# Spectral layer of a graph network: a loop over four groups of batches written out, with two groups' products side by side in each slot

**Profiler page.** The page is one execution under the profiler, slowest core; times in us unless marked ns, Lnnn a source line. Parts: engine busy times, 40 slices in busy tenths (PEclk is TensorE's granted clock), DMA queues, the critical chain, the costliest instruction groups (busy, mean ns, idle before and its releaser), DMA issues. The chain is left out here.

```text
span 6607.7 us, 109220 instructions
## 1 busy us (share of the span) xinstructions
PE 5302.0 (80%) x33047; PEld 3776.1 (57%) x33047; DVE 4521.4 (68%) x26831; ACT 2314.0 (35%) x7376; POOL 93.3 (1%) x128
## 2 busy tenths in 40 slices
PE   4666788888877759978999996997474689976999
PEld 4555566666666644445666664565252467744776
DVE  7888888888888873349999999886454333345333
ACT  2222222222222225528688986110020133311333
POOL 0000000000000000000000000000000000000000
PEclk9999999999999999979999998999787799986999
DMA  1000000000000000010000000000010000000000
GB/s 47 2 2 2 2 3 3 5 5 3 4 4 4 4 22 7 13 52 7 4 6 4 6 4 8 1 1 1 3 50 1 13 0 0 0 10 14 0 0 25
DMA packets 27826, 56.63 MB, mean 9 GB/s; under 512 B 6185, under 2 KB 16834, under 8 KB 25538
## 3 DMA queue, kind: packets, MB, share of 16 engines
q1 hardware_dynamic: 27330, 50.79, 2.2%
HBM read 38.20 MB, written 12.58 MB: 8 GB/s over the span
## 5 line engine op out<-in xcount | busy, mean ns | idle before, releaser
L2039 DVE SCALAR_TENSOR_TENSOR f_ACC<-f_yp,f_CG,f_ACC 128x128 f32<-128x128 f32 x1024 | 288.3, 344 | 461.7 <-DVEq L2037 461.7
L1984 PEld LDWEIGHTS f_yp<-f_W,f_hs 128*128 128x128 f32 x4096 | 490.1, 192 | 92.5 <-issue 91.8
L710 PE MATMUL h_small<-h_part,ones 128*128 128x2 f32 x1024 | 300.7, 363 | 294.6 <-DVE h_jd L579 198.6
L2015 ACT ACTIVATE f_hs<-f_hp,f_b 128x512 f32<-128x512 f32 x512 | 347.6, 685 | 539.9 <-ACTq L2014 539.9
L1918 PE MATMUL f_hp<-f_rows,f_W 128*128 128x512 f32 x1024 | 530.9, 601 | 5.1 <-ACT U L1928 2.9
L655 ACT ACTIVATE h_VW<-h_v,h_s 128x8 f32<-128x8 f32 (+3 forms) x512 | 154.8, 302 | 1082.5 <-DVE h_s L417 1082.5
L1054 ACT ACTIVATE e_XD<-e_X,e_scal 128x60 f32<-128x60 f32 x2048 | 527.7, 333 | 17.5 <-DVEq L918 15.7
L1974 PE MATMUL f_hp<-f_XT,f_W 128*128 x1024 | 485.7, 602 | 33.0 <-PEq L2268 33.0
L703 PEld LDWEIGHTS h_ax<-h_XM,h_parts 128*128 128x128 bf16 x11520 | 481.0, 114 | 41.0 <-issue 41.0
L710 PEld LDWEIGHTS h_small<-h_part,ones 128*128 128x128 f32 x1024 | 256.7, 311 | 415.3 <-DVE h_jd L579 287.6
L1984 PE MATMUL f_yp<-f_W,f_hs 128*128 128x128 f32 x4096 | 493.5, 275 | 0.0
(11 more groups left out here) (710 smaller groups left out, 11256.9 us busy)
## 6 DMA issues: line engine op xcount, KB each, us to landing
f_S<-in_f_W SPq DMA_DIRECT2D x64, 128.0 KB, 2.3
X<-in_x SPq DMA_DIRECT2D x1, 4096.0 KB, 16.2
held<-g0e_HL SPq DMA_DIRECT2D x16, 256.0 KB, 2.0
g_HL<-held SPq DMA_DIRECT2D x16, 256.0 KB, 2.8
f_W<-in_f_W SPq DMA_DIRECT2D x2, 2048.0 KB
spill<-f_xts SPq DMA_DIRECT2D x16, 256.0 KB, 2.0
f_rows<-spill SPq DMA_DIRECT2D x16, 256.0 KB, 2.6
f_W<-in_f_W SPq DMA_DIRECT2D x4, 1024.0 KB
```

Of the source, the lines that this page charges most:

```text
L710: nc.tensor.matmul(dots, C.ones[:, :], part[:, 2:4], start=True, stop=True).then_inc(dots_out, 1)
L1984: ins = nc.tensor.matmul(yp[:, u % 2, k, :], hs[:, u % 2, c, k * P:(k + 1) * P], W2[:, u * UC + c, :], start=(c == 0), stop=(c == UC - 1))
L2015: nc.scalar.activation(hs[:, u % 2, c, :], hp[:, u % 2, c, :], func, bias=b1[:, u * UC + c:u * UC + c + 1]).then_inc(hs_full, 1)
L2039: ins = V_.scalar_tensor_tensor(ACC[:, k, :], yp[:, u % 2, k, :], CG[:, k * E + e:k * E + e + 1], ACC[:, k, :], ALU.mult, ALU.add)
```

**Old kernel.**

- runs: 6604.96, 6608.44, 6618.2 us; median 6608.44 us
- profiled execution: 6609.97 us, its span 6607.7 us
- stage of the spectral layer's block: about 5019.6 to 5220.6 us of the span
- PE / DVE / ACT busy in the whole span: 5302.0 (80%) / 4521.4 (68%) / 2314.0 us (35%)

**Reference program.**

```python
_, U = jnp.linalg.eigh(L_norm)
agg = jnp.einsum('mn,bnd->bmd', U.T, features)
h = jax.nn.relu(agg @ W1 + b1)
out = h @ W2 + b2
return jnp.einsum('nm,bmd->bnd', U, out)
...
x = x + _L2_gnn_ref(_layernorm(x, axis=-1), adj, L2_gnn_W1, L2_gnn_b1, L2_gnn_W2, L2_gnn_b2)
```

**Patch.** The `Fori` loops go; each engine's code is written out over all 16 batches, and all semaphores count up to constants. PE's order is made of 21 slots (16 + LAG, LAG = 5). Slot s holds the aggregation of batch s+1, the W1 product of batch s, the W2 products of batch s-1, and one of the four PY blocks of the older group: block k = s - 5, that is node block k % 4 of group k // 4. DVE normalizes four batches at the start, and the tiles of batch b+4 after the O sum of batch b; the add of a PY block follows in the same step. ACT copies PA of batch b+1 before it makes HT of batch b. O gets a second buffer, one per group in turn. The sizes of all instructions stay, and so does their number, apart from waits, register and semaphore instructions. Its core:

```diff
--- before.py
+++ after.py
...
         GB = 4
-        XG = sb("XG", [P, GB * GT, D])
+        XG = sb("XG", [P, GB, GT, D])
         AG, HT = sb("AG", [P, 2, S]), sb("HT", [P, 2, S])
-        O = sb("O", [P, GT, GB, D])
+        O = sb("O", [P, 2, GT, GB, D])
...
-        ch = sem("ch")
         x_full, ag_made, ag_full, h_made, h_full, o_made, o_full = (sem(k) for k in ("x_full", "ag_made", "ag_full", "h_made", "h_full", "o_made", "o_full"))
-        y_made, y_free, warm, po_free = sem("y_made"), sem("y_free"), sem("warm"), sem("po_free")
+        y_made, y_added, warm = sem("y_made"), sem("y_added"), sem("warm")
+        LAG = 5
...
+                def rows(b):
+                    if b >= GB:
+                        dve.wait_ge(ag_made, b - GB + 1)
+                    for k in range(GT):
+                        t = b * GT + k
+                        ins = V_.tensor_scalar(XG[:, b % GB, k, :], X[:, t, :], mean[:, t:t + 1], rstd[:, t:t + 1], ALU.subtract, ALU.mult)
+                    ins.then_inc(x_full, 1)
+                def outputs(slot):
+                    k = slot - LAG
+                    g, n = k // NB, k % NB
+                    xs = X[:, g * GB * GT:(g + 1) * GB * GT, :].rearrange("p (b n) d -> p n b d", n=GT)[:, n, :, :]
+                    dve.wait_ge(y_made, k + 1)
+                    V_.tensor_tensor(xs, xs, PY[:, k % 2, :, :], ALU.add).then_inc(y_added, 1)
+                for b in range(GB):
+                    rows(b)
+                for b in range(B):
+                    dve.wait_ge(o_made, b + 1)
+                    V_.tensor_tensor(O[:, (b // GB) % 2, :, b % GB, :], PO[:, b % 2, :, :], b2[:, :].unsqueeze(1).broadcast_to([P, GT, D]),
+                                     ALU.add).then_inc(o_full, 1)
+                    if b + GB < B:
+                        rows(b + GB)
+                    if b + 1 >= LAG:
+                        outputs(b + 1)
+                for slot in range(B + 1, B + LAG):
+                    outputs(slot)
+                dve.wait_ge(y_added, B)
...
+                def agg(b):
+                    pe.wait_ge(x_full, b + 1)
+                    if b >= 2:
+                        pe.wait_ge(ag_full, b - 1)
+                    for s in range(NB):
+                        ins = nc.tensor.matmul(PA[:, b % 2, :], XG[:, b % GB, s, :], U[:, s, :], start=(s == 0), stop=(s == NB - 1))
+                    ins.then_inc(ag_made, 1)
+                agg(0)
+                for slot in range(B + LAG):
+                    if slot + 1 < B:
+                        agg(slot + 1)
+                    if slot < B:
+                        pe.wait_ge(ag_full, slot + 1)
+                        if slot >= 2:
+                            pe.wait_ge(h_full, slot - 1)
+                        nc.tensor.matmul(PH[:, slot % 2, :], W1[:, :], AG[:, slot % 2, :], start=True, stop=True).then_inc(h_made, 1)
+                    if 1 <= slot <= B:
+                        b = slot - 1
+                        pe.wait_ge(h_full, b + 1)
+                        if b >= 2:
+                            pe.wait_ge(o_full, b - 1)
                         for m in range(NB):
                             ins = nc.tensor.matmul(PO[:, b % 2, m, :], HT[:, b % 2, m * P:(m + 1) * P], W2[:, :], start=True, stop=True)
                         ins.then_inc(o_made, 1)
-                    pe.wait_ge(o_full, 1)
-                    pe.sem_inc(o_full, -1)
-                    for n in range(NB):
-                        pe.wait_ge(y_free, 1)
-                        pe.sem_inc(y_free, -1)
+                    if slot >= LAG:
+                        k = slot - LAG
+                        g, n = k // NB, k % NB
+                        pe.wait_ge(o_full, (g + 1) * GB)
+                        if k >= 2:
+                            pe.wait_ge(y_added, k - 1)
                         for m in range(NB):
-                            ins = nc.tensor.matmul(PY[:, n % 2, :, :], UT[:, m, n * P:(n + 1) * P], O[:, m, :, :], start=(m == 0), stop=(m == NB - 1))
+                            ins = nc.tensor.matmul(PY[:, k % 2, :, :], UT[:, m, n * P:(n + 1) * P], O[:, g % 2, m, :, :], start=(m == 0), stop=(m == NB - 1))
                         ins.then_inc(y_made, 1)
...
+                def aggregate(b):
+                    act.wait_ge(ag_made, b + 1)
+                    if b >= 2:
+                        act.wait_ge(h_made, b - 1)
+                    nc.scalar.activation(AG[:, b % 2, :], PA[:, b % 2, :], ACT.Copy).then_inc(ag_full, 1)
+                aggregate(0)
+                for b in range(B):
+                    if b + 1 < B:
+                        aggregate(b + 1)
+                    act.wait_ge(h_made, b + 1)
+                    if b >= 2:
+                        act.wait_ge(o_made, b - 1)
+                    nc.scalar.activation(HT[:, b % 2, :], PH[:, b % 2, :], ACT.Relu, bias=b1[:, 0:1]).then_inc(h_full, 1)
```

**After the run.** Faster: a run takes 0.91% less time than it did.

The changed kernel takes 6551.16 us (median of four runs, 6547.19 to 6553.19), the kernel before, timed beside it, 6607.95 us (6604.96 to 6618.2). The ratio is 0.9909 with a 95% interval of 0.9896 to 0.9921: 56.8 us less, where 56 were forecast.

The account below looks back on a forecast made before the run. The prediction took PE as nearest to a bound, with some 48 us idle in the stage. Its terms, 19.0 + 20.3 + 5.8 + 6.8 + 3.6 = 55.5, taken as 56 us, gave 6608.4 - 56 = 6552 us, range 6545 to 6558.

Parts of the forecast that it names:

- 1 group changes: Between groups, PE's pause from the last PY pass to the next aggregation goes: 6.35 us, three times, 19.0 us.
- 2 wait for HT: Ahead of the PO products, PE's wait for ACT's ReLU output goes: 1.27 us in each of 16 batches, 20.3 us.
- 3 wait for O: Ahead of the PY products, PE's four waits for the last sum into O go: 5.8 us.
- 4 ramps: At group starts, PE's slow passes while its clock rises: 6.8 us go, one ramp of 2.3 us stays.
- 5 head, in the stage: At the stage's start, PE needs 4 normalized tiles, not 16: first aggregation after 1.17 instead of 4.69 us, 3.5 us saved.
- PE's own work: PE's passes at full clock, which stay: 288 wide passes, 123.6 us, and PO, 15.5 us; together 139.1 us.
- Written-out code costs nothing on PE: Claim that PE's code without a loop adds zero time, taken from the attention layer, whose PE code is written out too.
- far bound of 11 us: Most that fetching written-out code could cost PE: one 0.21 us gap per 16 of its passes and weight loads.
- Rival A: In each slot PE still waits for ACT, 1.27 us x 16: 6573 us; chance 0.04.
- Rival B: Fetching written-out code stalls PE by up to 11 us: 6563 us; chance 0.05.
- Rival D: The older group's products run at the loop's end instead of within it; time as forecast, no case of its own.
- Rival C: PE's clock is not granted or swings in slots that change banks: slower than before, 6673 to 6688 us; chance 0.04.

Follow-up runs that it names:

- `e_unroll`: Against the kernel before: only the group loop written out, with counted semaphores, one O buffer and the old order of work on each engine; 6596.26 us, ratio 0.9983.
- `e_rows`: Against `e_unroll`: tiles normalized one batch at a time, four batches ahead; order of products on PE as before; 6574.1 us, ratio 0.9951 to the kernel before.
- `e_ponext`: Against the changed kernel: the W2 products of a batch right behind its W1 product, in the same slot; 6563.5 us, ratio 0.9935 to the kernel before.
- `e_lump`: Against the changed kernel: a group's four PY blocks together in one slot, one O buffer instead of two; 6551.64 us, ratio 0.9916 to the kernel before.
- `e_warm`: Against the changed kernel: twenty useless products on PE beside the statistics ahead of the stage; 6545.7 us, ratio 0.9910 to the kernel before.

**Why the prediction was right, step by step.**

Each term of the sum beside what the traces show. Of steps 1 to 3 a part came already with the loop's form, in `e_unroll`; for them the table adds that part and what the new order took off on top, in `e_rows` and `e_ponext`:

| step | forecast | measured | how read |
|---|---|---|---|
| 1 group changes | 19.0 | 19.0 | 3 x 1.30 by the loop's form, 3 x (4.88 + 0.16) by tiles ahead |
| 2 wait for HT | 20.3 | 21.5 | 16 x 0.30 by the form, 16.7 by the slot's distance |
| 3 wait for O | 5.8 | 6.1 | 4 x 0.52 by the form, 4 x 0.94 by order, and a little at PY's first pass |
| 4 ramps | 6.8 | 6.6 | 36.7 us for four starts; now 9.47 and three of 6.86 |
| 5 head, in the stage | 3.5 | 3.5 | 4.69 and 1.17 us |
| last add | 0 | 0.2 | 0.40 and 0.20 us behind the last pass |
| sum | 55.4 | 56.9 | stage 199.6 - 142.6 = 57.0 |

(The four starts before are 9.23, 9.76, 8.36 and 9.35 us.) The prediction had 3.6 us at the head, with a gain ahead of the first tile: that wait behind the barrier is 0.43 instead of 0.75 us, outside the stage as measured here. What came with the form adds up to more than the 8.8 us of `e_unroll`, because its four ramps took 2.4 us more.

- PE's own work was put at 139.1 us. The term that was off is PO: without a wait in front it takes 0.89 us (5039.94 to 5040.83), not 0.97, 1.3 us over 16 batches; the prediction had this as a bound of 1.8 us and did not take it. In the table these 1.3 us are what step 2 gave beyond its forecast. From first pass to the last add's end the prediction came to 142.5 us; it is 141.4 (5025.32 to 5166.70): 1.3 less for PO, 0.3 more for the ramp, 0.2 less ahead of the last add.
- The ramp that stays is 2.6 us, at 2.3 forecast and inside its bounds.
- "Written-out code costs nothing on PE" held: no gap named "issue" on its passes, 130.0 of 130 us busy. The row under the far bound of 11 us, DVE's gap of 0.21 us behind seven tiles, is gone in the written-out kernels, where 16 tiles stand in one row without a gap; it came with the loop's form.
- Where the prediction attributed step 2 to the order alone, 4.8 of its 21.5 us came already with the loop's form: the wait for HT is 0.78 us in `e_unroll`, where the order is that of the kernel before, and was 1.11. Whether it is the counting down that the wait lost was not tried by itself. The sum did not suffer, since both were in the change.
- Rival A: not seen; `e_ponext`, where PO has no slot between, puts the price of its wait at 16.7 us. Rival B: not seen. Rival D, the PY products in one piece behind the others, said the same time; `e_lump` is near to it and takes 1.2 us more.
- Rival C: changing banks in every slot cost no clock in the changed kernel (1.00 over 130 us), nor with waits of 0.78 us in each slot (`e_ponext`). The rule beside it (the Trainium skill, "TensorE: Matmul & The Clock Gate", section "A second HAM failure mode: psum-queue depth-cycling") names, together with the cycling through banks, short idle times of PE between groups of products. One fall of the clock came up behind such idle times, in `e_rows`: 1.7 us, behind 3 us in which PE was busy for 1.53. Three like places kept the clock. So the runs show that changing banks does not cost the clock by itself, and leave open what decided between those four places.
- The median fell by 56.8 us. In the profiles the span fell by 56.2: 57.1 in the stage, 0.25 at the barrier behind it, 2.85 in later stages, and 4.0 given back by the wandering start. The forecast left the 2.85 out and could not know the 4.0; that the two nearly cancel is luck of a few us. In the second profiles of both kernels the stage's part is the same 57.1 us and the span fell by 61.8, as there the changed kernel's start was 1.5 us earlier, not 4.0 later.

**What to carry to other kernels.**

When the busiest engine of a stage idles, put a whole slot of other work between a product and the one that needs its result through another engine, and make the inputs of the next group beside the work of this one; the time then is the sum of the engine's own passes, and could be forecast from their spacing to about 1 us here. Where the other work stands (one block per slot or four together) mattered little here (1.2 us), so the buffer that spreading needs can be saved. A stage that starts behind a barrier on an idle TensorE pays for the clock's ramp once, and useless products beside the preceding vector work took that away (2.5 us here).

**What was not expected of the hardware.**

A loop that the change does not touch runs at another pace. The statistics of the next stage and of the attention layer are the same loop of 16 instructions per turn; the pauses between turns, before and after the change, in the timelines (first two rows before: next stage, attention; then two after, in the same order):

```profile
5225.92 3.75 DVE L1646 BATCH_NORM_STATS2 f_ln_st<-X  x16 [0.25 <-issue]
...
5799.38 3.74 DVE L1646 BATCH_NORM_STATS2 g_ln_st<-X  x16 [0.48 <-issue]
```

```profile
5173.07 3.75 DVE L1646 BATCH_NORM_STATS2 f_ln_st<-X  x16 [0.76 <-issue]
...
5745.29 3.75 DVE L1646 BATCH_NORM_STATS2 g_ln_st<-X  x16 [0.26 <-issue]
```

The slower pace moved from the one place to the other (0.22 to 0.26 us a turn against 0.45 to 0.48, and 0.76 once), and all nine profiles of written-out kernels have it behind the stage. Over its three gaps the loop loses 0.96 us in the next stage and gains 0.68 us in the attention layer. The code in front of these loops has changed its length, so that where a loop lies may decide; that was not tried, and the cause stays open.

The second is the clock over the pause in `e_warm`: 2.95 us without a pass and no ramp, while 4.88 us at each group change of `e_unroll` brought one of 2.9 to 3.0 us. The length of the pause does not set the loss alone: in the kernel before, two pauses of 6.16 us each were followed by a loss of 1.5 and of 2.5 us.
